# Spike attention: the output bias is added to x by POOL instead of by a matmul in the output projection

### What does this kernel compute?

```python
def _L0_attn_a_ref(x, Wq, bq, Wk, bk, Wv, bv, Wo, bo, th_q, th_k):
    B, N, C = x.shape                       # 32, 256, 128
    H, D = 16, C // 16
    q = spike_fn(x @ Wq.T + bq, th_q)       # (u > th) as 0 or 1
    k = spike_fn(x @ Wk.T + bk, th_k)
    v = x @ Wv.T + bv
    q, k, v = (t.reshape(B, N, H, D) for t in (q, k, v))
    scores = jnp.einsum('bnhd,bmhd->bhnm', q, k) * (1.0 / math.sqrt(D))
    weights = jax.nn.sigmoid(scores)
    out = jnp.einsum('bhnm,bmhd->bnhd', weights, v).reshape(B, N, C)
    return out @ Wo.T + bo

x = x + _L0_attn_a_ref(_layernorm(x), ...)
x = x + _L0_ffn_ref(_layernorm(x), ...)     # and six more layers
```

### What was edited?

POOL adds `bo` to a sample's x as soon as VectorE has normalised that sample. The matmul that put the bias into `front` goes, the projection's two matmuls each start their own accumulation, and VectorE's addition of `front` to x waits for POOL's. `bo` moves, as 128 rows of 256 columns, into the weights that are loaded first; the matrix of ones for TensorE and the two rows of the bias go.

```diff
--- before.py
+++ after.py
@@ -36,7 +36,7 @@
 BLK = 16
 SHRINK = 2.0 ** -22
 NUDGE = 1.0 - 2.0 ** -22
-BIASES = {"bo": 2, "b_out": 4}
+BIASES = {"b_out": 4}
 
 
 class Chain:
@@ -81,7 +81,7 @@
         self.w2q = keep("w2q", [P, CHUNKS * C], F32R)
         self.b1 = keep("b1", [P, F_HID], F32R)
         self.ones_row = keep("ones_row", [P, F_HID], F32R)
-        self.ones128, self.windows_of = keep("ones128", [P, P], F32R), keep("windows_of", [P, P], F32R)
+        self.windows_of = keep("windows_of", [P, P], F32R)
         self.biases = keep("biases", [P, sum(BIASES.values()) * C], F32R)
         self.wq_lat = keep("wq_lat", [P, G_KV, P])
         self.wo_lat = keep("wo_lat", [P, G_KV, C])
@@ -228,7 +228,6 @@
         @block.gpsimd
         def _(pool):
             pool.wait_ge(w_in, 16)
-            pool.tensor_copy(core.ones128[:, :], core.col("ones"))
             pool.tensor_copy(core.identb[:, :], core.col("ident"))
             pool.tensor_copy(core.ones_row[:, :], core.col("ones")[:, 0:1].broadcast_to([P, F_HID]))
             pool.tensor_copy(core.windows_of[:, :], core.col("windows_of"))
@@ -539,6 +538,7 @@
         zeroed = sem("zeroed")
         normed, xT_ps, xT_sb, qk_ps, spiked, v_ps, v_sb, o_sb, y_ps, added = (
             sem(n) for n in ("normed", "xT_ps", "xT_sb", "qk_ps", "spiked", "v_ps", "v_sb", "o_sb", "y_ps", "added"))
+        biased = sem("biased")
         masked, scored, sigmoided, weighed = sem("masked"), sem("scored"), sem("sigmoided"), sem("weighed")
         block = ctx.enter_context(nc.Block())
 
@@ -549,6 +549,10 @@
         @block.gpsimd
         def _(pool):
             pool.memset(vp[:, :, :, :, :], 0.0).then_inc(zeroed, 1)
+            for s in range(B):
+                pool.wait_ge(normed, s + 1)
+                x = core.x[:, s].rearrange("p h c -> p (h c)")
+                pool.tensor_tensor(x, x, core.col("bo"), ALU.add).then_inc(biased, 1)
 
         @block.vector
         def _(dve):
@@ -593,6 +597,7 @@
 
             def add(s):
                 reach(dve, y_ps, s + 1)
+                dve.wait_ge(biased, s + 1)
                 core.add(dve, s, front[:, 0:2 * C]).then_inc(added, 1)
 
             def stats(k):
@@ -688,11 +693,9 @@
             def project(s):
                 reach(pe, o_sb, s + 1)
                 reach(pe, v_sb, min(s + 2, B))
-                pe.matmul(front[:, 0:2 * C], core.ones128[:, :], core.bias("bo"), start=True, stop=False,
-                          skip_group_check=True)
                 for half in range(2):
                     last = pe.matmul(front[:, half * C:(half + 1) * C], oT[:, s % 2, half * P:(half + 1) * P],
-                                     core.col("WoT"), start=False, stop=(half == 1), skip_group_check=True)
+                                     core.col("WoT"), start=True, stop=True)
                 last.then_inc(y_ps, 1)
 
             turn_x(0)
@@ -2102,8 +2105,9 @@
     put("th_q", i["L0_attn_a_th_q"][:, None])
     put("th_k", i["L0_attn_a_th_k"][:, None])
     put("bv", np.tile(i["L0_attn_a_bv"][None, :], (P, 1)))
+    put("bo", np.tile(i["L0_attn_a_bo"][None, :], (P, 2)))
     put("biases", np.concatenate([np.tile(v[None, :], (2, n)) for v, n in zip(
-        (i["L0_attn_a_bo"], i["L0_attn_b_b_out"]), BIASES.values())], 1))
+        (i["L0_attn_b_b_out"],), BIASES.values())], 1))
     put("WoT", i["L0_attn_a_Wo"].T)
     put("head_of", np.tile(np.kron(np.eye(4, dtype=np.float32), np.ones((S_DIM, 1), np.float32)), (4, 1)))
     rows = lambda w: np.concatenate([np.pad(w, ((0, 3 * P - FFN), (0, 0)))[t * P:(t + 1) * P] for t in range(3)], 1)
```

### Where does the old version spend its time?

How to read it: one execution, slowest core, us unless ns; L and a number is a source line. 1 busy time by engine, 2 the same in 40 slices (tenths; PEclk the granted TensorE clock), 3 DMA queues, 4 the chain that set the end, 5 groups by cost and what they waited for, 6 DMA issues and landing times. The chain is left out here.

```text
span 2042.9 us, 42744 instructions
## 1 busy us (share of the span) xinstructions
PE 1700.0 (83%) x16625; PEld 1141.1 (56%) x16625; DVE 1442.8 (71%) x2996; ACT 1077.0 (53%) x1863; POOL 255.6 (13%) x375
## 2 busy tenths in 40 slices
PE   4899997677776888757777699997979999999698
PEld 2344443455553656535555465546756777777476
DVE  7455454799994788859999533456773888888666
ACT  1688887556654322136656200124863555555487
POOL 2000000000001332300000011450000222222100
PEclk9999999799997999969999799997996999999899
DMA  5000000000000000001111300590000000000011
GB/s 209 2 2 2 2 2 1 0 0 1 1 1 1 1 1 1 1 0 34 39 31 32 103 0 0 186 383 20 0 0 1 3 3 3 3 3 3 1 36 46
DMA packets 60224, 59.30 MB, mean 29 GB/s; under 512 B 1936, under 2 KB 59536, under 8 KB 59664
## 3 DMA queue, kind: packets, MB, share of 16 engines
q1 hardware_dynamic: 60048, 56.82, 8.2%
HBM read 48.03 MB, written 8.78 MB: 28 GB/s over the span
## 5 line engine op out<-in xcount | busy, mean ns | idle before, releaser
L634 ACT ACTIVATE spike_w<-banks 128x1024 f32<-128x1024 f32 x256 | 244.6, 1025 | 45.3 <-PE banks L669 44.2
L1857 ACT ACTIVATE gqa_pr<-banks 128x768 f32<-128x768 f32 x128 | 104.0, 813 | 82.1 <-PE banks L1988 82.1
L1005 PE MATMUL banks<-wguT,fp_xqT 128*128 128x352 f32 x256 | 124.3, 574 | 25.9 <-ACT fp_xqT L944 22.0
L683 PE MATMUL banks<-spike_w,spike_vp 128*32 128x256 f32 x2048 | 137.9, 387 | 3.1 <-ACT spike_w L634 1.4
L1405 PE MATMUL banks<-taps_w,hyena_xnT 128*128 128x384 f32 x384 | 131.4, 493 | 0.0
L1596 DVE SCALAR_TENSOR_TENSOR ternary_hl<-banks,ternary_hr 128x512 fp32r<-128x512 f32 x128 | 86.1, 691 | 63.0 <-ACT ternary_hr L1635 62.9
L1764 POOL TENSOR_TENSOR gqa_pr<-gqa_pr 128x256 f32<-128x256 f32 x128 | 92.7, 725 | 298.5 <-ACT gqa_pr L1857 298.5
L151 DVE BATCH_NORM_STATS2 st<-x 128x6 f32<-128x128 f32 (+1 forms) x512 | 109.6, 279 | 18.7 <-DMA x<-scratch 11.0
L1791 DVE RECIPROCAL gqa_total<-gqa_total 128x128 f32<-128x128 f32 x128 | 119.9, 941 | 1.5 <-ACT gqa_total L1863 1.5
L1006 PE MATMUL banks<-wguT,fp_xqT 128*128 128x352 f32 x256 | 111.5, 521 | 0.0
L1776 DVE TENSOR_REDUCE gqa_nmx<-banks 128x2 f32<-128x256 f32 x128 | 52.2, 408 | 82.8 <-PE banks L1977 82.8
(11 more groups left out here) (264 smaller groups left out, 4339.5 us busy)
## 6 DMA issues: line engine op xcount, KB each, us to landing
hyena_toep<-filters SPq DMA_DIRECT2D x64, 512.0 KB, 7.9
x<-in_x SPq DMA_DIRECT2D x4, 1024.0 KB, 14.6
scratch<-x SPq DMA_DIRECT2D x16, 256.0 KB, 2.1
x<-scratch SPq DMA_DIRECT2D x16, 256.0 KB, 2.7
out<-x SPq DMA_DIRECT2D x16, 256.0 KB, 2.3
raw_weights<-in_wr SPq DMA_DIRECT2D x1, 2400.0 KB, 17.4
weights<-in_wf SPq DMA_DIRECT2D x1, 1351.5 KB, 7.7
raw_weights<-in_wr SPq DMA_DIRECT2D x1, 1187.5 KB, 12.6
```

Source lines behind the costliest of these rows:

```text
L634: act.activation(w[:, u % RING, 2 * half:2 * half + 2, :, :].rearrange("p g m n -> p (g m n)"), banks_of(u, half).rearrange("p a n -> p (a ...
L683: last = pe.matmul(outs[32 * g:32 * g + 32, :], vp[:, s % 2, mh, UNITS * g + j, :], w[:, u % RING, g, mh, :], start=(j == 0 and mh == 0), ...
L1005: pe.matmul(gate[:, half, :], xT_half, core.wguT[:, 0:FFN], start=True, stop=True)
L1857: act.activation(pr[:, n % 2, u, :, 0:ROW], Y2, ACT.Exp).then_inc(expd, 1)
```

### How fast was the old version?

| | |
|---|---|
| time, median of 3 runs | 2043.16 us (2039.17 to 2044.4) |
| the profiled execution's own time | 2044.69 us |
| its span | 2042.9 us |
| PE busy | 1700.0 us, 83% |
| DVE busy | 1442.8 us, 71% |
| ACT busy | 1077.0 us, 53% |
| POOL busy | 255.6 us, 13% |
| mean granted TensorE clock | 0.937 |
| in 200 to 250 us (spike stage): PE, DVE, ACT, POOL busy | 47.80, 25.83, 42.94, 0.00 us; granted clock 1.00 |

### Faster or slower?

The kernel needs nearly the same time, 0.23% less.

The kernel after takes 2036.52 us (median of 20 runs), the kernel before 2041.72 us (median of 20 runs): ratio 0.9977, 95% interval 0.9970 to 0.9984, so 4.7 us less by the ratio (3.3 to 6.1); the two medians lie 5.2 us apart. The ratio lies within 0.3% of 1. The profiled execution has a span of 2034.3 us (before 2042.9).

The account below looks back on a forecast made before the run. The prediction took TensorE's chain, with the bias matmul on it, to set the spike stage's period. From 2043.2 us it took off 7.0 (32 samples at 0.22) for 2036.2, and forecast 2036.3 us, range 2032.5 to 2041.0.

Parts of the forecast that it names:

- The path: Spike stage: ScalarE idles 0.43 us until a score matmul; the bias matmul lies on TensorE's chain that sets the period.
- The size: Spike stage: removing the bias matmul saves 0.22 us a sample, 7.0 us for 32 samples.
- POOL's addition: Spike stage: an added POOL addition per sample, about 0.73 us, done long before VectorE's own addition needs it.
- The prediction's fear: Spike stage: POOL and VectorE hinder each other in SBUF, 0.28 us net a sample, ending about 2052 us; little weight.
- The preparation: Weights' preparation: one POOL copy goes and bias operations shrink, but POOL waits for a later load anyway; counted 0.
- The likeliest of its three cases: Whole kernel: faster by over 0.3%, chance 0.57; the others were within 0.3%, 0.36, and slower, 0.07.

### Why the time was right and the size of the gain was not

**Main cause.** The change makes the kernel 4.7 us faster (3.3 to 6.1), because TensorE no longer runs the bias matmul between VectorE's copy of a sample's output and the next weighing, a step on the path that sets the spike stage's period. That step fell from 1.24 to 1.12 us, and the stage from first to last projection from 272.7 to 269.0 us, 3.7 us in 31 periods; from first to last copy it is 3.9 us, about 4.0 for 32 samples. Issuing the matmul twice lengthened the distance between the projections by the same 3.7 us (276.4 us, the time 3.3 us more), and moving it ahead of the wait for the copy, with POOL idle, gave the same as removing it (269.1 us, the time 3.9 us less).

**The path: right.** The prediction held that ScalarE waits each sample for TensorE, so that TensorE's chain sets the period. ScalarE's wait fell from 0.43 to 0.31 us as the chain grew shorter. It called ScalarE the busiest in name, which is a misreading: from 200 to 250 us of the kernel before, TensorE was busy for 47.80 us and ScalarE for 42.94. Nothing in its sum hung on that.

**The size: this step failed.** It took the 0.22 us between the start of the bias matmul and the start of the projection's first one as the saving, 7.0 us for 32 samples; the stage gave back 0.12 us a sample, about 4.0. Those 0.22 us held two things behind the wait: the load of the matrix of ones, 0.11 us (from 207.34 to the next load's start at 207.45), and the stream of 256 columns, 0.11 us. While the bias streamed, the projection's own first weight load ran under it (load at 207.45, matmul at 207.56). With the bias matmul gone, that load stands open behind the same wait in place of the load of the ones: in the trace after, the weights at 204.81 and the weighing 0.64 us later; before, it had come 0.54 us after the first projection matmul. One weight load is open in both kernels; what went is the slot behind it, 0.12 us. Right is to measure from the wait's end to the first instruction that both kernels have, the weighing. Before the change that was 208.10 - 207.34 = 0.76 us, with nothing in it that tells 0.22 from 0.12: the weight loads had to be read beside it.

The width of the bias matmul, varied in the kernel before, bears the overlap out. With 512 columns in place of 256 the stage grew by 3.5 us, 0.11 a sample; with 128 it shrank by 0.4 us only, 0.01 a sample, as the projection's weight load still had to be waited for. What this matmul added is, by these three widths, the longer of its own stream and the next weight load.

The Trainium skill, "TensorE: Matmul & The Clock Gate", under "LDWEIGHTS (loading the stationary operand)", puts a weight load at its columns over 1.2 in ns, an estimate of 107 ns for 128 columns. Under "Back-to-back issue gap" it puts an isolated matmul at N/2.4 + 2.5 ns at the full clock, an estimate of 109 ns for 256 columns. The rows agree: 0.11 us from the ones' weight load to the next one, 0.12 us a sample for the bias matmul. Under "Step-by-step: what each phase is for" it says that TensorE pulls weight loads ahead of running matmuls; the trace agrees, with the projection's load 0.11 us ahead of its matmul while the bias streams.

**POOL's addition: right.** The prediction called it free, as POOL's part is done long before VectorE's own addition. With POOL's addition left out, the stage from first to last projection took 269.0 us, as with it; with POOL's addition put beside the old bias matmul it took 272.7 us, as without it. The prediction's fear, POOL and VectorE hindering each other in SBUF, shows once: at the stage's start, where POOL begins between two normalisations, four VectorE pieces take 1.52 us instead of 1.12. The first row is of the kernel before, the others of the kernel after.

```profile
56.04 1.12 DVE L127 TENSOR_SCALAR spike_xn<-x,mean,rstd 128x128 f32<-128x128 f32 x4 [2.10 <-POOL spike_vp L551]
```

```profile
56.26 1.52 DVE L127 TENSOR_SCALAR spike_xn<-x,mean,rstd 128x128 f32<-128x128 f32 x4 [2.10 <-POOL spike_vp L551]
56.91 0.69 PE L652 MATMUL banks<-weights,spike_xn 128*128 128x128 f32 x2 [11.22 <-DVE spike_xn L127]
56.94 0.75 POOL L555 TENSOR_TENSOR x<-x,weights 128x256 f32<-128x256 f32 x1 [0.72 <-DVE spike_xn L127]
57.70 0.41 DVE L566 COPY spike_xnT<-banks 128x256 f32<-128x256 f32 x1
```

It is POOL's doing: with POOL's addition left out the four pieces take 1.12 us again, and with it beside the old bias matmul 1.44. In the steady state POOL starts when both normalisations are done, and what VectorE does beside it, adding a PSUM bank to x, keeps its 0.42 us. The Trainium skill, "SBUF — State Buffer", under "SBUF: two separate sides", says that POOL and VectorE exclude each other on one pair of ports when VectorE's instruction is in a two-port mode or has two inputs in SBUF. The rows fit that: the addition, whose second input is in PSUM, didn't stretch, and the normalisation, with one input in SBUF and its output there, did. That the normalisation ran in a two-port mode is not shown by any row.

**The preparation: right, 0 counted.** The prediction gave nothing for the POOL copy that goes from the weights' preparation. VectorE's last step there began at 45.73 us after the change and at 45.52 before; nothing was gained.

**Why the total met the forecast.** The prediction's sum is 2043.2 - 7.0 = 2036.2 us; it forecast 2036.3, and 2036.52 was measured. The kernel before, taken in 20 runs instead of 3, has a median of 2041.7, 1.4 us under the start of the sum, and the gain is 1.8 us smaller by the medians (5.2), 2.3 by the ratio (4.7). The two misses nearly cancel. That is luck; the time is no proof of the sum. The likeliest of its three cases, at 0.57, was faster by over 0.3%; it was 0.23%, so that case didn't come.

**What the traces' spans would have misled to.** They differ by 8.6 us, not 4.7. Up to the last projection it is 4.6 us: 3.9 of it between the copies, 0.7 ahead of the first copy (at 74.5 us before, 73.8 after), where no bias matmul has run yet. The first copy also comes anywhere from 74.0 to 75.0 us in the four other kernels with the matmul behind the wait. Another 3.4 us are in the Hyena stage, a later layer that the change doesn't touch. TensorE's busy time and mean granted clock from 1375 to 1400 us (columns: stretch, its length, busy and count, clock, DMA share, GB/s), before, after, and with the bias matmul issued twice:

```profile
1375.00:1400.00 25.00, 21.74 (x222) 0.86 0.29 101
```

```profile
1375.00:1400.00 25.00, 23.38 (x229) 1.00 0.06 22
```

```profile
1375.00:1400.00 25.00, 21.67 (x249) 1.00 0.38 135
```

Before the change the granted clock is 0.86 there, so for a part of it TensorE ran at the lower of its two levels, 1.2 GHz; in the other two it is 1.00, 2.4 GHz all through. From 1340 to 1375 us TensorE had been granted 1.00 and was busy for 31.55 of 35 us before, for 31.08 after. From the first normalisation of the Hyena stage to the first of the next stage took 256.6 us before, 254.1 with the matmul twice, and 253.2 after. Three of the eight profiled executions have 0.86 there, all with the bias matmul in place: the kernel before, the one with POOL's addition beside the matmul and the one with 512 columns. Their Hyena stages took 256.6 to 256.8 us, those of the other five 253.2 to 254.4. With the matmul twice, or 128 columns wide, the clock stayed at 1.00, so it doesn't follow the bias matmul. What sets the clock back there in some executions and not in others, the runs leave open.

The same shows in the times. Runs with a lower mean granted clock took longer here: the 31 runs of the kernel before beside which the matmul was doubled, moved, or joined by POOL average 2045.7 us at 0.937 and 2040.7 at 0.941. Over runs with a mean clock of 0.940 and more, a choice made after the fact, that kernel averages 2040.6 us (27 runs) and the kernel after 2036.5 (17 runs, not taken beside those): 4.1 us less, where the stage's periods say 4.0. The 0.7 us by which the measured 4.7 exceeds 4.0 is well within the interval, 3.3 to 6.1.

### What carries over to other kernels?

Here a matmul taken out of a run of matmuls gave back the longer of its column stream and the weight load hidden under it, 0.12 us, not the 0.22 us between two starts: its own weight load was replaced by the next one's, which now stands open behind the same wait. One place with three widths shows it; elsewhere it is to be tested. Measure from the end of the wait to the first instruction that both versions share, and read the weight loads beside the matmuls. Before moving such work to another engine, look whether it can stand ahead of the wait: here moving the bias matmul there, with one more wait and nothing removed, was worth the same within the intervals (3.9 against 4.7 us).

### What did the runs show of the hardware?

- A bias matmul over the full array, in the middle of a run, added 0.12 us a sample at 256 columns and 0.11 more at 512, but nearly nothing was saved at 128 (0.01 us): a weight load of 128 columns, 0.11 us from one load's start to the next, runs under it, even though both use all 128 rows of the array.
- A VectorE normalisation that ran beside POOL's addition of 128x256 float32 stretched: four of them took 1.52 us instead of 1.12. VectorE's addition with one input in PSUM kept its 0.42 us beside it.
- The stage repeats so exactly that the distance from first to last projection agrees to 0.1 us between kernels with the same path (269.0, 269.0, 269.1; 272.7, 272.7), where single runs of the whole kernel lie some 4 us either side of the median. For a change of 0.2% it told the theories apart better than the times did.
